# A two-stage logic tower on one core: the first block product by halves of the batch, and one pair of sums moved

## The chip, the cores and the metric

The kernel runs on one core of a Trainium2 chip. The metric is the device time of one execution in microseconds (us). Before the change the median of 3 runs is 537.64 us (537.47 to 538.33).

## What is computed

Eight embedding tables are read at 512 rows each (one id for each table and each of 512 batch rows), which gives e[512, 8, 1024]. The logic layer and the top network on it, in fp32:

```
t   = tanh(relu(e[:, not_idx] @ Wn1 + bn1) @ Wn2 + bn2)        # two fields
iv  = e with the two fields replaced by t
and_out = relu(concat(iv[:, a0], iv[:, a1]) @ Wa1 + ba1) @ Wa2 + ba2   # two pairs
or_out  = the same for one pair with Wo1, bo1, Wo2, bo2
z = (sum(and_out) + or_out + sum of the fields in no pair) / count
h = relu(concat(z, dense) @ W_top1 + b_top1)
h = relu(h @ W_top2 + b_top2)
y = h @ W_top3
```

Which fields are negated and paired comes as data (`not_idx`, `and_pairs`, `or_pairs`), so the kernel works out its row numbers on the chip.

## The kernel before, in words

Each fp32 matrix is split in two parts of type fp32r, hi and lo; a product of two tiles is three matmuls (`three`, lines 541 to 543: hi x hi, w_hi with x_lo, w_lo with x_hi). ScalarE makes the hi parts (a copy to fp32r; lines 726, 750, and 780 for the first tiles), VectorE the lo parts (a subtraction; lines 896, 907 and 909, and 991 for the first tiles). The splits live in rings of three tiles; a tile t holds two k blocks of 128 (two "halves", `half`), and `k_tile(n, i, p, half)` runs the four output blocks m of one half: 12 matmuls of 128 x 128 weights with 512 batch columns. So a tile is 24 matmuls.

The three large stages NOT1, NOT2 and AND handle two fields at once, in the manner of Strassen and Winograd: seven block products instead of eight, of sums of w blocks (`w_sum`, added up by DMA that POOL issues) and sums of x blocks (`make_t`, lines 925 to 934). In NOT1 the order is 0, 5, 1, 2, 3, 4, 6. A product ends in a set of four PSUM banks; there are two sets. `first_part(i)` (VectorE, line 958, two instructions) adds a set to the outputs of NOT1 and signals `parted`. `first_part(REST)` is the last use of the even set's content by NOT1 before product 6's; TensorE waits for it (`banks_free`) before the first product of NOT2. In VectorE's loop over tiles t (lines 1060 to 1081) an iteration holds, in this order: the sums for the product that ended three tiles back, `split_w(t)`, `split_x(t)`, `make_t(t + 1)`, `first_part(REST)` where its turn is, and `turn(...)` (line 970), a transpose of gathered rows in blocks of 32, which has its own list of due tiles (`turn_at`).

The start: SP loads the integers, then weight tiles. POOL makes the identity. VectorE turns the integers into row numbers (lines 974 to 985; `link` is a step whose end the next one waits for, `step` only counts it), POOL gathers the rows (line 457), first a half row for each of the four batch tiles (`rows_00`, signals `rows_in[0..3]`), then the other half rows of the first field (`rows_01`), then the second field (`rows_1`). TensorE runs filler transposes of the identity (`keep_warm`, line 557: 50, and 5, 5, 5, 12 behind the four tiles) and transposes each tile as it lands (`transpose_half`, line 552, four each, into the odd bank set). ScalarE and VectorE split each transposed tile of 128 batch rows straight from PSUM (`first_x`), for both k blocks pairs of the first product at once, and signal `x_hi_ready` and `x_ready`. When all four are split TensorE runs product 0: tile 0 (lines 602 and 603), 16 transposes of `rows_01`, tile 1 (608, 609), then product 5's first half (610), whose block m waits until ScalarE (m even, `first_act`) or VectorE (m odd, `first_dve`, lines 1053 and 1055) has copied bank m of product 0 out.

VectorE's own order there: the row numbers; `split_w(0)`, `split_w(1)`; `first_lo` for the four tiles (line 991); `field_rows_i` (999); some 40 small linked instructions that make row numbers of quarters, flags and weights of fields (lines 1002 to 1045, the last `mix_bias`, 1044); then it waits for 8 transposed tiles and copies the turned tiles 2 and 3 (`raw(1, 0, 2)`, line 995); then `split_w` and `split_x` for tiles 2 and 3, and the two bank copies. ScalarE's `split_x(2)` waits for that raw copy. The parts of `raw` on ScalarE are line 774, its bank copies line 791.

```python
for bt in range(BT):
    first_lo(bt)
dve.tensor_copy(field_rows_i[:, :, :], ids_f).then_inc(rows_ready, 1)
...
dve.wait_ge(transposed, 2 * BT)
raw(1, 0, 2)
for t in (2, 3):
    split_w(t)
    split_x(t)
dve.wait_ge(first_done, 2)
dve.tensor_copy(out_tiles(NOT1, 1, 0, 1, 1), banks(even(NOT1), 1, 1)).then_inc(first_dve, 1)
```

Of the kernel before, what the change touches and what calls it, by code (L numbers as in the profile page):

```python
# [13 lines left out]
SCRATCH = 4096  # L14
N_SLOTS = 8
WARM_UP = 50
WARM_MORE = (5, 5, 5, 12)
Q = 4
R = P // Q
RING = 3  # L20
# [28 lines left out]
def logic_tower(nc, dense, setup_ints, quarter_ids, table, Wn1, Wn2, Wa1, Wa2, Wo1, Wo2, Wt1, Wt2, bias_cols, out):  # L49
# [118 lines left out]
    with ExitStack() as ctx:  # L168
# [49 lines left out]
        def scratch(n, dt=F32):  # L218
            at, used_cols[0] = used_cols[0], used_cols[0] + n
            v = setup[:, at:at + n]  # L220
            return v if dt == F32 else v.bitcast(dt)

        N_INTS = N_SLOTS + NF + BT * NF
        ints_i = scratch(N_INTS, I32)
        ints_f = scratch(N_INTS)
        fields_f = ints_f[:, 0:N_SLOTS]
        first_f = ints_f[:, N_SLOTS:N_SLOTS + NF]
        ids_f = ints_f[:, N_SLOTS + NF:N_INTS].rearrange("p (t f) -> p t f", f=NF)
        field_no_i = scratch(NF, I32)
        field_no = scratch(NF)  # L230
        is_field = scratch(N_SLOTS * NF).rearrange("p (s f) -> p s f", s=N_SLOTS)
# [305 lines left out]
        def _(pe):  # L537
# [17 lines left out]
            def keep_warm(n):  # L555
                for _ in range(n):
                    pe.transpose(mm[:, even(NOT1), 0, 0:P], ident[:, :], ident[:, :])

            def k_tile(n, i, p, half):
                t = pair(n, i, p)  # L560
                if half == 0:
                    pe.wait_ge(w_ready, t + 1)
                    pe.wait_ge(x_ready, x_count(t))
                for m in range(KH):
                    if n == NOT1 and i == 5 and p == 0 and half == 0:
                        pe.wait_ge(first_dve if m % 2 else first_act, m // 2 + 1)
                    ins = three(mm[:, bank_set(n, i), m, :], t % RING, cols_of(half, m), x_hi[:, t % RING, half, :],
                                x_lo[:, t % RING, half, :], begins(n, i) and p == 0 and half == 0,
                                p == KP[n] - 1 and half == 1)
                    if n == NOT1 and i == 0 and p == 1 and half == 1 and m < KH - 1:  # L570
                        ins.then_inc(first_done, 1)
                if half == 1:
                    ins.then_inc(used, 1)

            def banks_free(n, i):
# [17 lines left out]

            pe.wait_ge(ident_made, 2)
            keep_warm(WARM_UP)
            for bt in range(BT):
                pe.wait_ge(rows_in[bt], 16)
                transpose_half(rows_00[:, bt, :], bt)
                keep_warm(WARM_MORE[bt])


            k_tile(NOT1, 0, 0, 0)
            k_tile(NOT1, 0, 0, 1)
            for bt in range(BT):
                pe.wait_ge(raw_act, 1 + bt // 2)
                pe.wait_ge(rows_in[BT + bt], 16)
                transpose_half(rows_01[:, bt, :], bt)
            k_tile(NOT1, 0, 1, 0)
            k_tile(NOT1, 0, 1, 1)
            k_tile(NOT1, 5, 0, 0)  # L610
            for bt in range(BT):
                if bt < 2:
# [269 lines left out]
        def _(dve):  # L882
# [79 lines left out]
            def turn(u):  # L962
# [3 lines left out]
                if slot >= 6:  # L966
# [6 lines left out]
            dve.wait_ge(numbered, 1)  # L973
            step(dve.tensor_copy(field_no, field_no_i))
            dve.wait_ge(ints_in, 16)
            link(dve.tensor_copy(ints_f, ints_i))
            step(dve.tensor_tensor(ids_f, ids_f, first_f.unsqueeze(1).to_broadcast([P, BT, NF]), ALU.add))
            link(dve.tensor_tensor(is_field, fields_f.unsqueeze(2).to_broadcast([P, N_SLOTS, NF]),
                                   field_no.unsqueeze(1).to_broadcast([P, N_SLOTS, NF]), ALU.is_equal))
            link(dve.tensor_tensor(picked, is_field[:, 0:2, :].unsqueeze(1).to_broadcast([P, BT, 2, NF]),  # L980
                                   ids_f.unsqueeze(2).to_broadcast([P, BT, 2, NF]), ALU.mult))
            link(dve.tensor_reduce(rows_f, picked, AX.X, ALU.add))
            dve.tensor_scalar(rows_i[:, :, 0:1], rows_f[:, :, 0:1], 2.0, None, ALU.mult).then_inc(rows_ready, 1)
            dve.tensor_scalar(rows_i[:, :, 1:2], rows_f[:, :, 0:1], 2.0, 1.0, ALU.mult, ALU.add)
            dve.tensor_copy(rows_i[:, :, 2:3], rows_f[:, :, 1:2]).then_inc(rows_ready, 1)
            split_w(0)
            split_w(1)

# [8 lines left out]
            for bt in range(BT):  # L997
                first_lo(bt)
            dve.tensor_copy(field_rows_i[:, :, :], ids_f).then_inc(rows_ready, 1)

            NS = N_SLOTS - 2
            dve.wait_ge(q_ids_in, 16)
# [57 lines left out]
            for t in range(4, W_OR):  # L1060
                if t == 26:
                    reg.update(load_regions(dve))
                over = ends(t - RING)
                if over and over[0] == NOT1 and over[1] in (1, 2, 3, 4, 6):
                    first_part(over[1])
                elif over and over[0] != NOT1 and over[1] in (3, 4, 5):
                    part(*over)
                if t == 4:
                    make_t(5)
                split_w(t)  # L1070
                split_x(t)
                if t == 4:
                    dve.wait_ge(transposed, 4 * BT)
                    raw(1, 1, 2)
                elif t + 1 < W_OR:
                    make_t(t + 1)
                if ends(t - RING - 1) == (NOT1, 4):
                    first_part(REST)
                if t in turn_at:
                    turn(turn_at[t])  # L1080
# [163 lines left out]
```

## Time and profile before

| | |
|---|---|
| median of 3 runs | 537.64 us (537.47 to 538.33) |
| the profiled execution | 537.35 us |
| its span | 535.5 us |
| TensorE matmul busy | 528.9 us, 99% of the span, 2381 matmuls |
| VectorE busy | 396.4 us, 74% |
| ScalarE busy | 229.5 us, 43% |
| POOL busy | 241.2 us, 45% |
| DMA | 95.64 MB, mean 179 GB/s |
| granted TensorE clock | 1.00 throughout |

In the rows below PE is TensorE's matmuls, PEld its weight loads, DVE VectorE, ACT ScalarE, POOL GpSimd. Matmuls are pipelined: the length of one (390 ns) is longer than the distance between two, so the pace is read from starts. A row of a line of time may hold several instructions in a row (x4), with the time from the first one's start to the last one's end. L541 is line 541 of the kernel before.

### The profile page before, as it was taken

What the parts mean: (1) busy time and instruction counts of PE and PEld (TensorE: products, weight loads), DVE (VectorE), ACT (ScalarE), POOL (GpSimd) and SP (SyncE); (2) the same over time, 40 slices, a digit from 0 to 9 for tenths busy, and PEclk for the clock granted to TensorE, in tenths of its full rate; (3) what the DMA queues carried; (4) which work ended last, traced back from release to release, by engine and by line L of the source; (5) the groups of instructions that cost most, each with busy time, mean ns of one, the idle gap of its engine ahead of it and who ended that gap; (6) DMA issues with size and microseconds to landing.
All of it is one profiled execution on the core that took longest, in us unless ns stands there. A gap on an engine that the chain in (4) does not pass through costs nothing.

```text
span 535.5 us, 6124 instructions
## 1 busy us (share of the span) xinstructions
PE 528.9 (99%) x2381; PEld 437.7 (82%) x2381; DVE 396.4 (74%) x376; ACT 229.5 (43%) x253; POOL 241.2 (45%) x195
## 2 busy tenths in 40 slices
PE   8999999899999999999999999999999999999998
PEld 8888888788888888888888888888888888888885
DVE  4869799985878798755968887867873994694742
ACT  3536345564558443535354454223232623222422
POOL 5363818048425885572543857455452640000000
DMA  6996879378495887775553545879875789432200
GB/s 181 339 275 101 157 221 220 96 129 186 122 293 170 192 177 143 149 137 106 156 159 120 178 138 159 312 255 302 304 279 195 241 293 248 137 118 80 80 0 1
DMA packets 38048, 95.64 MB, mean 179 GB/s; under 512 B 4534, under 2 KB 5174, under 8 KB 38018
## 3 DMA queue, kind: packets, MB, share of 16 engines
q0 software_dynamic: 20480, 54.74, 40.7%
q1 hardware_dynamic: 17250, 40.40, 23.1%
q8 instruction: 19, 0.31, 0.2%
q10 hardware_dynamic: 288, 0.09, 0.1%
q14 instruction: 11, 0.09, 0.1%
HBM read 93.12 MB, written 2.10 MB: 178 GB/s over the span
## 4 chain that ended last, share of the span: by engine, by line
PE 93%; DVE 4%; DMA 1%; POOL 1%; ACT 1%; issue 0%; DVEq 0%; ACTq 0%
PE mm L541 31%; PE mm L542 30%; PE mm L543 30%; PE mm L552 1%; DVE acc L958 1%; POOL fld L457 1%; DMA fld<-table,rows_i 1%; DVE w_lo L896 1%; DVE x_lo L907 0%; DVE x_lo L909 0%; DMA fld<-setup_ints 0%; DVE fld L970 0%; PE mm L706 0%; DVE fld L995 0%; DVE acc L925 0%
## 5 line engine op out<-in xcount | busy, mean ns | idle before, releaser
L541 PE MATMUL mm<-x_hi,w_hi 128*128 128x512 f32 x744 | 290.2, 390 | 2.2 <-DVE acc L958 1.6
L543 PE MATMUL mm<-x_hi,w_lo 128*128 128x512 f32 x744 | 289.5, 389 | 0.0
L542 PE MATMUL mm<-x_lo,w_hi 128*128 128x512 f32 x744 | 289.5, 389 | 0.0
L541 PEld LDWEIGHTS mm<-x_hi,w_hi 128*128 128x128 f32 x744 | 139.7, 188 | 32.6 <-DVE acc L958 2.0
L543 PEld LDWEIGHTS mm<-x_hi,w_lo 128*128 128x128 f32 x744 | 139.7, 188 | 28.9
L542 PEld LDWEIGHTS mm<-x_lo,w_hi 128*128 128x128 f32 x744 | 139.7, 188 | 28.7
L457 POOL DMA_INDIRECT nat<-table,quarter_rows x96 | 130.9, 1363 | 62.0 <-DVE fld L970 34.6
L726 ACT ACTIVATE w_hi<-w_ring 128x1024 fp32r<-128x1024 f32 x69 | 73.1, 1062 | 181.1 <-PE mm L543 174.7
L896 DVE TENSOR_TENSOR w_lo<-w_ring,w_hi 128x1024 fp32r<-128x1024 f32 x69 | 84.1, 1218 | 71.8 <-ACT w_hi L726 71.8
L457 POOL DMA_INDIRECT fld<-table,field_rows_i x32 | 45.8, 1432 | 47.6 <-DVE fld L1098 34.8
L726 ACT ACTIVATE w_hi<-w_sum 128x1024 fp32r<-128x1024 f32 x24 | 25.5, 1062 | 64.0 <-PE mm L543 48.2
L970 DVE STREAM_TRANSPOSE fld<-nat 128x1024 f32<-128x1024 f32 x24 | 51.6, 2149 | 0.0
L896 DVE TENSOR_TENSOR w_lo<-w_sum,w_hi 128x1024 fp32r<-128x1024 f32 x24 | 29.2, 1215 | 27.3 <-ACT w_hi L726 27.3
L750 ACT ACTIVATE x_hi<-fld 128x1024 fp32r<-128x1024 f32 (+1 forms) x40 | 41.9, 1049 | 7.2 <-DVE fld L934 3.2
L909 DVE TENSOR_TENSOR x_lo<-fld,x_hi 128x1024 fp32r<-128x1024 f32 x30 | 36.6, 1221 | 1.6 <-ACT x_hi L750 1.4
L476 POOL DMA_DIRECT2D w_sum<-Wn x12 | 15.6, 1296 | 47.5 <-DVE w_lo L896 28.0
L1098 DVE SCALAR_TENSOR_TENSOR fld<-fld,rem_e 128x1024 f32<-128x1024 f32 x28 | 34.7, 1279 | 0.5 <-DMA fld<-table,field_rows_i 0.5
L476 POOL DMA_DIRECT2D w_sum<-Wa x12 | 15.5, 1351 | 15.5 <-DVE w_lo L896 11.2
L770 ACT ACTIVATE acc<-acc,bias 128x512 f32<-128x512 f32 x24 | 15.3, 709 | 1.4 <-DVE acc L944 1.4
L907 DVE SCALAR_TENSOR_TENSOR x_lo<-fld,x_hi 128x1024 fp32r<-128x1024 f32 x10 | 12.2, 1222 | 4.3 <-ACT x_hi L750 4.3
L457 POOL DMA_INDIRECT fld<-table,rows_i x12 | 12.5, 1038 | 6.2 <-issue 3.3
L958 DVE TENSOR_TENSOR acc<-mm,acc 128x1024 f32<-128x1024 f32 x12 | 14.1, 1222 | 1.5 <-PE mm L543 1.4
(111 smaller groups left out, 300.6 us busy)
## 6 DMA issues: line engine op xcount, KB each, us to landing
w_ring<-Wa SPq DMA_DIRECT2D x24, 512.0 KB, 4.2
w_ring<-Wo SPq DMA_DIRECT2D x24, 512.0 KB, 4.6
w_ring<-Wn SPq DMA_DIRECT2D x16, 512.0 KB, 4.7
w_sum<-Wn POOLq DMA_DIRECT2D x12, 512.0 KB, 5.8
w_sum<-Wa POOLq DMA_DIRECT2D x12, 512.0 KB, 6.1
w_ring<-Wt SPq DMA_DIRECT2D x5, 512.0 KB, 3.4
w_sum<-Wn SPq DMA_DIRECT2D x4, 512.0 KB, 6.1
w_ring<-Wn POOLq DMA_DIRECT2D x4, 512.0 KB, 10.0
```

The costliest lines, as they stand in the source:

```text
L457: pool.indirect_dma_start(rows, None, tab, bass.IndirectOffsetOnAxis(ap=index, axis=0)).then_inc(signal, 16)
L476: pool.dma_start(as_pair(w_sum[:, c, :]), weight_block(n, mh, kh, p), accum_op=ALU.add).then_inc(chain_added[c], 16)
L541: pe.matmul(bank, wh, xh, start=first, stop=False, skip_group_check=True)
L542: pe.matmul(bank, wh, xl, start=False, stop=False, skip_group_check=True)
L543: return pe.matmul(bank, wl, xh, start=False, stop=last, skip_group_check=True)
L726: act.activation(w_hi[:, t % RING, :], w_source(t), ACT.Copy).then_inc(w_hi_ready, 1)
L750: act.activation(flat(x_hi[:, t % RING, :, :]), src, ACT.Copy, scale=sign).then_inc(x_hi_ready, 1)
L896: dve.tensor_tensor(w_lo[:, t % RING, :], w_source(t), w_hi[:, t % RING, :].bitcast(F32), ALU.subtract).then_inc(w_ready, 1)
L909: dve.tensor_tensor(lo, src, hi, ALU.subtract).then_inc(x_ready, 1)
L958: dve.tensor_tensor(to, banks(even(NOT1) if i == REST else bank_set(NOT1, i), 2 * h, 2), to if i in (3, 4, 6) else s, ALU.add if i in (3, ...
L970: dve.transpose(to.rearrange("p k (g r) -> p g k r", g=Q), nat[:, u % 2, :].rearrange("p (g c k) -> p g k c", g=Q, k=KT)).then_inc(turned, 1)
L1098: dve.scalar_tensor_tensor(rem_sum[:, bt, :], rem_rows[:, bt, :], rem_e[:, f:f + 1], rem_sum[:, bt, :], ALU.mult, ALU.add).then_inc(rem_us ...
```

## The change

It has three parts.

1. TensorE runs product 0 in two halves of the batch (`first_tile`, 256 columns a matmul). The first half (batch tiles 0 and 1) starts when two tiles are split; the transposes of tiles 2 and 3 stand between its pieces. `first_tile(p, half, part)` is a tile's k block on one half of the batch. The 16 transposes of `rows_01` stand behind the second half's tile 0. The fillers behind tiles 2 and 3 go, 12 stand behind tile 1.
2. `first_part(REST)` stands one tile earlier in VectorE's loop (at t = 14 instead of 15), ahead of that tile's `turn`.
3. In the setup the integers are not copied as a whole; the sums read them directly, the match of the field and the product with the row numbers is one instruction, and the second field's rows are worked out behind the first's. The copy of the first rows and the comparison `is_field` over 64 elements move behind `field_rows_i`.

```diff
--- before.py
+++ after.py
@@ -14,7 +14,7 @@
 SCRATCH = 4096
 N_SLOTS = 8
 WARM_UP = 50
-WARM_MORE = (5, 5, 5, 12)
+WARM_MORE = (5, 12)
 Q = 4
 R = P // Q
 RING = 3
@@ -220,12 +220,12 @@
             v = setup[:, at:at + n]
             return v if dt == F32 else v.bitcast(dt)
 
-        N_INTS = N_SLOTS + NF + BT * NF
-        ints_i = scratch(N_INTS, I32)
-        ints_f = scratch(N_INTS)
-        fields_f = ints_f[:, 0:N_SLOTS]
-        first_f = ints_f[:, N_SLOTS:N_SLOTS + NF]
-        ids_f = ints_f[:, N_SLOTS + NF:N_INTS].rearrange("p (t f) -> p t f", f=NF)
+        ints_i = scratch(N_SLOTS + NF + BT * NF, I32)
+        first_i = ints_i[:, N_SLOTS:N_SLOTS + NF]
+        ids_i = ints_i[:, N_SLOTS + NF:N_SLOTS + NF + BT * NF].rearrange("p (t f) -> p t f", f=NF)
+        fields_f = scratch(N_SLOTS)
+        first_f = scratch(NF)
+        ids_f = scratch(BT * NF).rearrange("p (t f) -> p t f", f=NF)
         field_no_i = scratch(NF, I32)
         field_no = scratch(NF)
         is_field = scratch(N_SLOTS * NF).rearrange("p (s f) -> p s f", s=N_SLOTS)
@@ -567,9 +567,21 @@
                     ins = three(mm[:, bank_set(n, i), m, :], t % RING, cols_of(half, m), x_hi[:, t % RING, half, :],
                                 x_lo[:, t % RING, half, :], begins(n, i) and p == 0 and half == 0,
                                 p == KP[n] - 1 and half == 1)
-                    if n == NOT1 and i == 0 and p == 1 and half == 1 and m < KH - 1:
+                if half == 1:
+                    ins.then_inc(used, 1)
+
+            def first_tile(p, half, part):
+
+                cols = slice(part * B // 2, (part + 1) * B // 2)
+                if half == 0:
+                    pe.wait_ge(w_ready, p + 1)
+                    pe.wait_ge(x_ready, BT // 2 * (part + 1))
+                for m in range(KH):
+                    ins = three(mm[:, even(NOT1), m, cols], p, cols_of(half, m), x_hi[:, p, half, cols],
+                                x_lo[:, p, half, cols], part == 0 and p == 0 and half == 0, p == 1 and half == 1)
+                    if part == 1 and p == 1 and half == 1 and m < KH - 1:
                         ins.then_inc(first_done, 1)
-                if half == 1:
+                if part == 1 and half == 1:
                     ins.then_inc(used, 1)
 
             def banks_free(n, i):
@@ -593,20 +605,30 @@
 
             pe.wait_ge(ident_made, 2)
             keep_warm(WARM_UP)
-            for bt in range(BT):
+            def first_half_row(bt):
                 pe.wait_ge(rows_in[bt], 16)
                 transpose_half(rows_00[:, bt, :], bt)
+
+            for bt in range(2):
+                first_half_row(bt)
                 keep_warm(WARM_MORE[bt])
 
 
-            k_tile(NOT1, 0, 0, 0)
-            k_tile(NOT1, 0, 0, 1)
+
+            first_tile(0, 0, 0)
+            first_half_row(2)
+            first_tile(0, 1, 0)
+            first_half_row(3)
+            first_tile(1, 0, 0)
+            first_tile(1, 1, 0)
+            first_tile(0, 0, 1)
+            first_tile(0, 1, 1)
             for bt in range(BT):
                 pe.wait_ge(raw_act, 1 + bt // 2)
                 pe.wait_ge(rows_in[BT + bt], 16)
                 transpose_half(rows_01[:, bt, :], bt)
-            k_tile(NOT1, 0, 1, 0)
-            k_tile(NOT1, 0, 1, 1)
+            first_tile(1, 0, 1)
+            first_tile(1, 1, 1)
             k_tile(NOT1, 5, 0, 0)
             for bt in range(BT):
                 if bt < 2:
@@ -973,16 +995,17 @@
             dve.wait_ge(numbered, 1)
             step(dve.tensor_copy(field_no, field_no_i))
             dve.wait_ge(ints_in, 16)
-            link(dve.tensor_copy(ints_f, ints_i))
-            step(dve.tensor_tensor(ids_f, ids_f, first_f.unsqueeze(1).to_broadcast([P, BT, NF]), ALU.add))
-            link(dve.tensor_tensor(is_field, fields_f.unsqueeze(2).to_broadcast([P, N_SLOTS, NF]),
-                                   field_no.unsqueeze(1).to_broadcast([P, N_SLOTS, NF]), ALU.is_equal))
-            link(dve.tensor_tensor(picked, is_field[:, 0:2, :].unsqueeze(1).to_broadcast([P, BT, 2, NF]),
-                                   ids_f.unsqueeze(2).to_broadcast([P, BT, 2, NF]), ALU.mult))
-            link(dve.tensor_reduce(rows_f, picked, AX.X, ALU.add))
-            dve.tensor_scalar(rows_i[:, :, 0:1], rows_f[:, :, 0:1], 2.0, None, ALU.mult).then_inc(rows_ready, 1)
-            dve.tensor_scalar(rows_i[:, :, 1:2], rows_f[:, :, 0:1], 2.0, 1.0, ALU.mult, ALU.add)
-            dve.tensor_copy(rows_i[:, :, 2:3], rows_f[:, :, 1:2]).then_inc(rows_ready, 1)
+            step(dve.tensor_copy(fields_f, ints_i[:, 0:N_SLOTS]))
+            link(dve.tensor_tensor(ids_f, ids_i, first_i.unsqueeze(1).to_broadcast([P, BT, NF]), ALU.add))
+            link(dve.scalar_tensor_tensor(picked[:, :, 0, :], field_no.unsqueeze(1).to_broadcast([P, BT, NF]),
+                                          fields_f[:, 0:1], ids_f, ALU.is_equal, ALU.mult))
+            link(dve.tensor_reduce(rows_f[:, :, 0], picked[:, :, 0, :], AX.X, ALU.add))
+            dve.tensor_scalar(rows_i[:, :, 0], rows_f[:, :, 0], 2.0, None, ALU.mult).then_inc(rows_ready, 1)
+            dve.tensor_scalar(rows_i[:, :, 1], rows_f[:, :, 0], 2.0, 1.0, ALU.mult, ALU.add)
+            link(dve.scalar_tensor_tensor(picked[:, :, 1, :], field_no.unsqueeze(1).to_broadcast([P, BT, NF]),
+                                          fields_f[:, 1:2], ids_f, ALU.is_equal, ALU.mult))
+            link(dve.tensor_reduce(rows_f[:, :, 1], picked[:, :, 1, :], AX.X, ALU.add))
+            dve.tensor_copy(rows_i[:, :, 2], rows_f[:, :, 1]).then_inc(rows_ready, 1)
             split_w(0)
             split_w(1)
 
@@ -997,6 +1020,9 @@
             for bt in range(BT):
                 first_lo(bt)
             dve.tensor_copy(field_rows_i[:, :, :], ids_f).then_inc(rows_ready, 1)
+            link(dve.tensor_copy(first_f, first_i))
+            link(dve.tensor_tensor(is_field, fields_f.unsqueeze(2).to_broadcast([P, N_SLOTS, NF]),
+                                   field_no.unsqueeze(1).to_broadcast([P, N_SLOTS, NF]), ALU.is_equal))
 
             NS = N_SLOTS - 2
             dve.wait_ge(q_ids_in, 16)
@@ -1074,7 +1100,7 @@
                     raw(1, 1, 2)
                 elif t + 1 < W_OR:
                     make_t(t + 1)
-                if ends(t - RING - 1) == (NOT1, 4):
+                if over == (NOT1, 4):
                     first_part(REST)
                 if t in turn_at:
                     turn(turn_at[t])
```

## Rows read from the trace of the kernel before

**Rows 1.** The page, busy time, share of the span and instructions of TensorE.

```profile
PE 528.9 (99%) x2381; PEld 437.7 (82%) x2381; DVE 396.4 (74%) x376; ACT 229.5 (43%) x253; POOL 241.2 (45%) x195
```

**Rows 2.** Waits of TensorE: us in total, times, longest us.

```profile
PE mm L541 <- DVE acc L958: 1.6, 1, 1.6
PE mm L541 <- DVE acc L1053: 0.5, 1, 0.5
```

**Rows 3.** Order of time to 15 us: start us, us, engine, line, operation.

```profile
1.62 7.40 PE L557 MATMUL mm<-ident 128*128 128x128 f32 x50 [1.62 <-POOL ident L453]
...
2.86 0.19 DVE L976 CAST fld<-fld 128x48 f32<-128x48 int32 x1 [1.69 <-DMA fld<-setup_ints]
...
4.42 1.18 POOL L457 DMA_INDIRECT fld<-table,rows_i  x1 [2.85 <-DVE rows_i L985]
...
9.89 0.65 PE L552 MATMUL mm<-ident,fld 128*128 128x128 f32 x4
...
10.37 0.71 PE L557 MATMUL mm<-ident 128*128 128x128 f32 x5
...
10.57 0.60 ACT L780 ACTIVATE x_hi<-mm 128x512 fp32r<-128x512 f32 x1 [0.43 <-PE mm L552]
11.20 0.69 DVE L991 TENSOR_TENSOR x_lo<-mm,x_hi 128x512 fp32r<-128x512 f32 x1 [0.34 <-ACT x_hi L780]
...
12.73 0.75 PE L552 MATMUL mm<-ident,fld 128*128 128x128 f32 x4
...
13.32 1.47 PE L557 MATMUL mm<-ident 128*128 128x128 f32 x12
...
14.15 0.69 DVE L991 TENSOR_TENSOR x_lo<-mm,x_hi 128x512 fp32r<-128x512 f32 x1 [0.72 <-ACT x_hi L780]
...
14.99 0.47 PE L541 MATMUL mm<-x_hi,w_hi 128*128 128x512 f32 x1 [0.20 <-DVE x_lo L991]
```

**Rows 4.** Order of time, VectorE's setup list and the copy behind it.

```profile
20.88 0.17 DVE L1033 TENSOR_TENSOR fld<-fld 128x8 f32<-128x8 f32 x1
21.08 0.17 DVE L1034 TENSOR_TENSOR fld<-fld 128x8 f32<-128x8 f32 x1
...
22.62 0.17 DVE L1044 SCALAR_TENSOR_TENSOR mix_bias<-bias 128x8 f32<-128x8 f32 x1 [0.15 <-DVE rem_t L1041]
...
23.11 1.22 DVE L995 COPY fld<-mm 128x1024 f32<-128x1024 f32 x1 [0.32 <-PE mm L552]
```

**Rows 5.** Order of time of TensorE near 20 us; then its busy time by stretch.

```profile
20.54 2.53 PE L552 MATMUL mm<-ident,fld 128*128 128x128 f32 x16
...
22.79 0.20 PEld L541 LDWEIGHTS mm<-x_hi,w_hi 128*128 128x128 f32 x1
...
22.91 0.19 PEld L542 LDWEIGHTS mm<-x_lo,w_hi 128*128 128x128 f32 x1
...
200.00:300.00 100.00, 100.00 (x443) 82.84 (x442) 74.24 (x60) 46.79 (x48) 52.11 (x40) 1.00 0.61 141
```

**Rows 6.** Order of time, 27 to 30 us: bank copies, and TensorE behind them.

```profile
27.29 1.19 ACT L791 ACTIVATE acc<-mm 128x512 f32<-128x512 f32 x2
...
28.93 0.69 DVE L1053 COPY acc<-mm 128x512 f32<-128x512 f32 x1
...
29.67 0.50 PE L541 MATMUL mm<-x_hi,w_hi 128*128 128x512 f32 x1 [0.47 <-DVE acc L1053]
```

**Rows 7.** Order of time near 98 us: VectorE's queue, then TensorE.

```profile
87.67 2.36 DVE L958 TENSOR_TENSOR acc<-mm,acc 128x1024 f32<-128x1024 f32 x2 [0.35 <-PE mm L543]
...
92.21 2.17 DVE L970 STREAM_TRANSPOSE fld<-nat 128x1024 f32<-128x1024 f32 x1
...
97.65 4.84 DVE L958 TENSOR_TENSOR acc<-mm,acc 128x1024 f32<-128x1024 f32 x4
...
98.13 0.39 PE L543 MATMUL mm<-x_hi,w_lo 128*128 128x512 f32 x1
...
100.08 0.50 PE L541 MATMUL mm<-x_hi,w_hi 128*128 128x512 f32 x1 [1.56 <-DVE acc L958]
```

## The prediction

> **What bounds the kernel now.** I read the page first: TensorE is busy for 528.9 of 535.5 us [rows 1], so only two things can change the time: how early its long stream of matmuls starts, and where it stands still. The list of waits by engine comes next. After the warm-up TensorE waits for others at two places that matter: 1.6 us for VectorE's line 958 and 0.5 us for VectorE's line 1053 [rows 2]. Then the order of time around both, and around the start. From about 30 us to 98 us and from 100 us to the end the stream has no gap, so what the start costs and what the wait at 98 us costs simply add up.
>
> The start [rows 3]: TensorE runs 50 filler transposes from 1.62 to 9.02 us, then turns the first half rows of the four batch tiles, with fillers between. The second tile's four transposes start at 9.89 us, ScalarE starts to split it at 10.57 (0.68 later), VectorE's low part starts at 11.20 (0.63 later) and ends at 11.89. The fourth tile comes at 12.73 us, its low part from 14.15 to 14.84, and the first product starts at 14.99, 0.15 us behind it. Until then TensorE does only fillers: that is what the change goes for.
>
> Behind it there is a second chain, which the page's shares hide. After the fourth low part VectorE works down its setup list, one small linked instruction after the other, and the last (line 1044) starts at 22.62 us; only then is it free for the copy of the next turned tiles (line 995), at 23.11 us, where the record says it waited for TensorE's transposes [rows 4]. So VectorE came there 0.3 to 0.4 us ahead of TensorE, no more. From that copy a fixed chain (copy, two splits of x, one of w, copy of a bank, lines 995, 909, 896, 909, 1053) leads to 29.67 us, where TensorE gets bank 1 for product 5 and the gapless stream begins [rows 6].
>
> **Setup with fewer links.** Before, the integers are there at 2.86 us and the first gather is issued at 4.42 [rows 3]. Of five linked steps at 0.21 to 0.26 us one goes, and one (the copy) is no longer waited for before the next: I estimate 0.35 us. It costs and gains nothing: TensorE cannot turn tile 0 before the 50 fillers end, at 9.02 us, and turned it without a wait; tiles 2 and 3 are wanted later than before. The cover is the filler transposes.
>
> **First product by halves.** TensorE now needs only two tiles' low parts. The 12 fillers behind tile 1 start at 10.37 and take 12 x 0.109 = 1.31 us, to 11.68; the low part ends at 11.89; with the same 0.15 us the first half matmul starts at 12.04, instead of 14.99.
>
> The pitch of a matmul with 256 columns is not in the trace. Full ones stand 0.226 us apart (443 in 100 us, at a granted clock of 1.00, the higher level of 2.4 GHz) [rows 5]; transposes with 128 columns stand 0.109 apart ((1.47 - 0.27)/11, with 0.27 for the length of one) [rows 3]; two weight loads start 0.12 us apart where nothing holds them (22.79 and 22.91) [rows 5]. So a half costs between 0.109 and 0.226 us; I take 0.12, next to half a full one (0.113) and to the spacing of the loads, and keep both ends. TensorE's own work for the product becomes 96 x 0.12 = 11.5 us instead of 48 x 0.227 = 10.9. The Trainium skill ("TensorE: Matmul & The Clock Gate", section Back-to-back issue gap) gives 262 cycles for 256 columns, which would be 0.109 us; the start of the next paragraph would come 0.26 us earlier by it, and the spacing of full matmuls here (0.226, where it gives 0.216) speaks for a little more.
>
> Time of the fourth tile: 12.04 + 12 x 0.12 = 13.48, transposes of tile 2 take 0.48 (9.89 to 10.37), another 12 halves to 15.40, then tile 3's transposes. They started at 12.73 before, and its data have long landed. Its low part starts at 15.40 + 0.68 + 0.63 = 16.71, **2.56 us later** than 14.15. The whole setup list of VectorE stands behind that low part, and the change adds two linked steps to it: the copy of the first rows (0.21, the spacing at 20.88 and 21.08 [rows 4]) and the comparison over 64 elements (0.26, as the same step cost at the start), 0.47 us together. VectorE is free not at 22.71 (0.08 before the end of line 1044, as its instructions overlap) but at 22.71 + 2.56 + 0.47 = 25.74 us. TensorE meanwhile: tile 3 turned 15.88, 48 more halves to 21.64, the 16 transposes (1.9 us, without the gap of 2.53 before [rows 5]) to 23.6, the last 24 halves to 26.5. So the transposes are no longer what the copy waits for; VectorE is. It starts the copy at 25.74 instead of 23.11: **+2.63 us**. The chain behind it is the same work in the same order, so bank 1 comes free at 29.67 + 2.63 = 32.3 us. TensorE stands idle from 26.5 until ScalarE has copied bank 0 (its first copy ended near 27.9, now 30.5), works 0.7 us and waits again. All that it won at the start is lost in that hole. The other queues: ScalarE's raw copies come behind its fourth split at 16.7 and are done near 18.5, before the transposes want the banks at 21.6; POOL and the weight loads on SP are released by gathers and splits that are earlier or as late relative to the stream as before, and gain slack with it. The fourth signal to POOL's queue (a wait for the quarter rows) comes about 3 us later, but POOL reaches that wait only after all gathers of the start and the first sums of w.
>
> **The sums w next to C22's.** Before, line 958's pair for REST stands behind two splits, a turn of 2.17 us (92.21) and the sum of the next chain, and comes at 97.65; TensorE, last started at 98.13, is due at 98.36 and starts at 100.08 [rows 7]. That is 1.72 us, and 0.10 more since the first matmul after a stop has 0.33 us to the next. Now the pair stands at the turn's old place, 92.21, ends near 94.5, and the turn and splits move back 2.3 us: the second tile of the new product is split by 94.5 + 2.1 + 2.3 = 98.9, and wanted 24 matmuls behind 98.36, near 103.8. What is late next is the pair of four sums at 97.65 (product 6), which ends at the old time, 102.4, and is wanted at 109. So the whole stop goes: **-1.82 us**.
>
> **Sum** against the profiled execution (537.35 us, with 535.5 in the span): 537.35 + 2.63 - 1.82 = 538.16. The median of the runs is 0.29 above that execution, so 538.45, say **538.5 us**, 0.16% over 537.64. A measurement of this kernel can tell 0.2%, 1.07 us, from no change.
>
> **Rivals.**
> A, the forecast: 538.5, with 537.9 to 539.2 for the unknowns (pitch 0.109 gives 0.26 less, 0.14 gives 0.5 more; steps of the setup 0.2 either way). Chance 0.44.
> B, as A, and the clock falls in the hole. TensorE would be idle for about 4 us at 26.5 and nearly so until 32.3. The trace has no such hole, and the granted clock reads 1.00, but the first 50 fillers show a price: 49 spacings took 7.13 us where 49 x 0.109 is 5.34, 1.8 us for a start from rest [rows 3]. Then 540.3; if it stays low twice as long, 542. It decides from the length of the hole: the longest idle time now is 1.6 us and costs 0.1 us. Chance 0.30. The same page of the Trainium skill (section Part 1: The HAM clock gate) says that the clock halves after the engine has been idle and returns only after sustained work; by that rule the hole at 26.5 us is a risk that the bare idle time understates, and the start of this trace agrees.
> C, the halves cost as much as full ones (0.226): the product takes 21.7 us, TensorE ends it near 36.7, and comes to bank 1 of product 5 at 37.4 instead of 29.67; with the 1.8 back, +5.9: 543.5. The rows on loads speak against it. 0.04.
> D, the other sign: VectorE's setup list is not in the way. If its 8.5 us [rows 3, 4] hold waits for others that are over by then, or its steps go faster beside an idle POOL, the copy waits for the transposes alone, from about 23.6, +0.5 us, and the time is 537.64 + 0.5 - 1.8 = 536.3. It decides where the list is over 2 us shorter; its steps stand evenly 0.2 us apart, each linked to the last, which speaks against it. 0.11.
> E, the stop at 98 us stays or finds another cause (TensorE comes to the first product of the stage NOT2 and waits for the second tile's split, put back by 2.3 us): 537.64 + 2.6 = 540.3. The 5 us of slack speak against it. 0.05.
> F, the two terms just cancel, or the change does little of what it says: 537.2 to 537.9. 0.06.
>
> **Numbers.** Faster: D, 0.11. Same: F and some three quarters of A, whose middle is 0.8 us over and whose border is 1.07: 0.38. Slower: the rest of A, B, C and E: 0.51. The range 537.2 to 541.0 holds A, B, E and F and leaves out C, D and the doubled B.
>
> **What would show it.** Right: first half matmul near 12.0 us; halves 0.12 us apart; fourth low part near 16.7; VectorE's setup ending near 25.8 and line 995's copy started at once, with no wait for TensorE; a hole on TensorE of some 4 us from 26.5 and its restart near 32.3; no wait at the start of NOT2's first product; matmul spacing of 0.227 behind 32.3 (0.45 for a stretch there would be B). Wrong: a copy at 23.6 that waited for transposes (D), matmuls of product 5 before 30 us, or a stop near 98 to 102 us (E).

## The result: slower by 0.55%, 540.58 us

The changed kernel takes 540.58 us (median of 6 runs, 539.35 to 541.50); the kernel before took 537.32 in the same series. The ratio is 1.0055, with a 95% interval of 1.0038 to 1.0071: slower, by 3.3 us. The time lies in the stated range; the forecast value, 538.5, does not describe what happened, the rival B (540.3) does. The profiled execution is the quickest of the six, 539.35 us with a span of 537.5, 2.0 us over the profiled one before; what the other five spent more is in no profile. Two executions far off the rest, 3064.79 us of the kernel before and 1380.94 us of a kernel below, are left out of the ratios.

Page of the changed kernel, its busy times and the granted clock in 40 slices:

```profile
PE 529.4 (98%) x2419; PEld 440.1 (82%) x2419; DVE 397.0 (74%) x379; ACT 229.6 (43%) x253; POOL 245.5 (46%) x195
...
PEclk9979999999999999999999999999999999999999
```

The row of clocks did not exist on the page before, since nothing was below full. Here the third slice (27 to 40 us) is lower. Busy time is as before to 0.5 us, although 38 more matmuls are recorded (48 from the halves, less 10 fillers): of the 2.0 us between the two profiles 1.5 are idle time of TensorE, and 0.5 are busy time, in which slower matmuls stand against fewer fillers. The waits of TensorE in the changed kernel (us in total, times, longest):

```profile
PE mm L541 <- DVE w_lo L918: 4.0, 1, 4.0
PE mm L557 <- POOL ident L453: 1.6, 1, 1.6
PE mm L541 <- DVE x_lo L1014: 0.2, 1, 0.2
```

Both rows of [rows 2] are gone, the stop at 98 us with them, and one new wait of 4.0 us stands there. The order of time shows where (changed kernel; lines are its own: 1014 is 991 before, 1018 is 995, 1070 is 1044, 1079 is 1053, 813 is 791):

```profile
10.04 1.47 PE L557 MATMUL mm<-ident 128*128 128x128 f32 x12
11.70 0.36 PE L541 MATMUL mm<-x_hi,w_hi 128*128 128x256 f32 x1 [0.19 <-DVE x_lo L1014]
...
16.45 0.69 DVE L1014 TENSOR_TENSOR x_lo<-mm,x_hi 128x512 fp32r<-128x512 f32 x1 [1.23 <-ACT x_hi L802]
17.14 0.17 DVE L1023 CAST fld<-fld 128x8 f32<-128x8 int32 x1
17.34 0.23 DVE L1024 TENSOR_TENSOR fld<-fld 128x64 f32<-128x64 f32 x1
...
25.34 0.17 DVE L1070 SCALAR_TENSOR_TENSOR mix_bias<-bias 128x8 f32<-128x8 f32 x1 [0.15 <-DVE rem_t L1067]
25.42 1.22 DVE L1018 COPY fld<-mm 128x1024 f32<-128x1024 f32 x1
...
26.06 0.28 PE L543 MATMUL mm<-x_hi,w_lo 128*128 128x256 f32 x1
...
28.97 1.22 DVE L918 TENSOR_TENSOR w_lo<-w_ring,w_hi 128x1024 fp32r<-128x1024 f32 x1
...
29.59 1.06 ACT L813 ACTIVATE acc<-mm 128x512 f32<-128x512 f32 x2
...
30.32 0.77 PE L541 MATMUL mm<-x_hi,w_hi 128*128 128x512 f32 x1 [3.98 <-DVE w_lo L918]
31.24 0.68 DVE L1079 COPY acc<-mm 128x512 f32<-128x512 f32 x1
31.98 0.80 PE L541 MATMUL mm<-x_hi,w_hi 128*128 128x512 f32 x1
```

The first product starts 3.3 us earlier than before and its last matmul starts at 26.06. But the fourth low part comes at 16.45, 2.30 later than [rows 3] have it; the list runs behind it; and line 1018 starts at 25.42 with no wait for TensorE in its record, where the same copy waited 0.32 us in [rows 4]. TensorE stands still until 30.32. The profile names line 918 as releaser, but the split of w that ends at 30.2 is that of tile 3, which this matmul does not need; the one of tile 2 had been signalled before. What it needed and what ended at 30.2 too is ScalarE's copy of bank 0 (line 813, the first of two in 1.06 us). Then the clock (busy time by stretch of the changed kernel, 1 us each; the third number from the right is the granted clock):

```profile
27.00:28.00 1.00, 0.00 (x0) 0.00 (x0) 0.94 (x2) 1.00 (x2) 0.36 (x1) 1.00 0.80 299
28.00:29.00 1.00, 0.00 (x0) 0.00 (x0) 1.00 (x2) 1.00 (x2) 1.00 (x2) 0.70 0.31 96
...
33.00:34.00 1.00, 1.00 (x4) 0.81 (x3) 0.00 (x0) 0.00 (x0) 0.69 (x2) 0.50 1.05 174
...
36.00:37.00 1.00, 1.00 (x11) 1.00 (x10) 0.00 (x0) 0.21 (x1) 0.08 (x1) 1.00 1.09 262
```

It fell from 2.4 to 1.2 GHz near 28.4 us, about 2 us after TensorE's last matmul, and came back near 35.1. In between, from 32.57 to 35.13 us, the matmuls start 0.43 us apart instead of 0.23. From the matmul that gets bank 1 to the next transposes it takes 3.67 us (31.98 to 35.65) where the kernel before took 2.20 (29.67 to 31.87): 1.47 us.

### The profile page after: what moved, and what is told of

Read it like the earlier page. It is cut to its first block, busy times and chain, and to the rows that moved or that the text cites. A ratio compares the mean times of both kernels' runs of the same rounds, so it can differ in the third digit from the quotient of the medians.

```text
span 537.5 us, 6206 instructions
## 1 busy us (share of the span) xinstructions
PE 529.4 (98%) x2419; PEld 440.1 (82%) x2419; DVE 397.0 (74%) x379; ACT 229.6 (43%) x253; POOL 245.5 (46%) x195
## 4 chain that ended last, share of the span: by engine, by line
PE 96%; DVE 2%; ACT 1%; issue 0%; POOL 0%; POOLq 0%; DVEq 0%; ACTq 0%
PE mm L541 31%; PE mm L543 31%; PE mm L542 31%; PE mm L557 1%; PE mm L552 1%; PE mm L728 0%; DVE x_lo L1014 0%; DVE x_lo L931 0%; ACT x_hi L802 0%; DVE w_lo L918 0%; DVE fld L1018 0%; ACT x_hi L772 0%; DVE fld L1033 0%; DVE fld L1035 0%; PE mm L701 0%
## 5 line engine op out<-in xcount | busy, mean ns | idle before, releaser
L541 PE MATMUL mm<-x_hi,w_hi 128*128 128x512 f32 (+1 forms) x760 | 294.2, 387 | 4.2 <-DVE w_lo L918 4.0
L542 PE MATMUL mm<-x_lo,w_hi 128*128 128x512 f32 (+1 forms) x760 | 293.0, 386 | 0.0
L543 PE MATMUL mm<-x_hi,w_lo 128*128 128x512 f32 (+1 forms) x760 | 293.0, 386 | 0.0
L541 PEld LDWEIGHTS mm<-x_hi,w_hi 128*128 128x128 f32 x760 | 143.3, 189 | 34.1 <-DVE w_lo L918 4.1
L543 PEld LDWEIGHTS mm<-x_hi,w_lo 128*128 128x128 f32 x760 | 143.2, 188 | 28.7
L542 PEld LDWEIGHTS mm<-x_lo,w_hi 128*128 128x128 f32 x760 | 143.4, 189 | 28.4
L457 POOL DMA_INDIRECT nat<-table,quarter_rows x96 | 132.8, 1384 | 64.4 <-DVE fld L992 37.7
L457 POOL DMA_INDIRECT fld<-table,field_rows_i x32 | 49.2, 1537 | 41.8 <-DVE fld L1124 34.7
L772 ACT ACTIVATE x_hi<-acc 128x1024 fp32r<-128x1024 f32 x14 | 14.7, 1048 | 1.7 <-DVE acc L947 1.2
```

The lines of the kernel that those rows point to most:

```text
L457: pool.indirect_dma_start(rows, None, tab, bass.IndirectOffsetOnAxis(ap=index, axis=0)).then_inc(signal, 16)
L541: pe.matmul(bank, wh, xh, start=first, stop=False, skip_group_check=True)
L542: pe.matmul(bank, wh, xl, start=False, stop=False, skip_group_check=True)
L543: return pe.matmul(bank, wl, xh, start=False, stop=last, skip_group_check=True)
L772: act.activation(flat(x_hi[:, t % RING, :, :]), src, ACT.Copy, scale=sign).then_inc(x_hi_ready, 1)
```

## Experiments

Two measures are used: the ratio of the runs to the kernel before, and in the profile the distance from the first tile's transposes (8.86 us before, the end of the 50 fillers) to the 16 transposes behind product 5's first quarter (31.87 before): 23.01 us. The two ends, in the kernel before and in the changed one:

```profile
31.87 2.09 PE L552 MATMUL mm<-ident,fld 128*128 128x128 f32 x16
...
35.65 2.07 PE L552 MATMUL mm<-ident,fld 128*128 128x128 f32 x16
```

In the changed kernel the distance is 35.65 - 8.53 = 27.12. It is free of the warm-up, whose end varied from 8.47 to 9.79 us between the profiled executions of this study. With the whole product it is not free of the gathers: there the first product starts 5.2 to 6.4 us behind the first tile's transposes, as the fourth tile lands.

**REST alone.** In the kernel before:

```diff
-                if ends(t - RING - 1) == (NOT1, 4):
+                if over == (NOT1, 4):
```

> The kernel before with the pair for REST alone moved one tile earlier. Theory: TensorE's stop at 98 us (1.72 us and 0.1 for the restart) goes and nothing takes its place, ratio to the kernel before 0.9966, about 535.5 us; no wait of TensorE on the line of the sums is left. Rival (the turn and the splits put back by 2.3 us come late elsewhere): a new wait of TensorE between 98 and 130 us, and 536.5 to 537.5 us.

Measured: 0.9966 (0.9953 to 0.9979), 535.29 us; distance 23.07. TensorE has no wait behind 30 us:

```profile
PE mm L552 <- DMA fld<-table,rows_i: 0.5, 1, 0.5
PE mm L541 <- DVE acc L1053: 0.5, 1, 0.5
```

The theory's number exactly; nothing took the stop's place.

**REST taken back** in the changed kernel (the same edit, reversed).

> The changed kernel with the pair for REST at its old place. Theory (the two parts add up): 1.8 us over the changed kernel, 542.4 us for its median 540.6, with the stop of 1.6 us back in front of the first product of the second stage. Rival (the later start gives VectorE room there, so that the move was worth nothing in the changed kernel): no stop, 540.6 us.

Measured: 1.0095 (1.0080 to 1.0110), 542.14 us, with a wait of 1.6 us for the pair of sums. Against the changed kernel that is 0.40%, 2.1 us (expected 1.8), and the distance, 27.10, is the changed kernel's. The parts add up, and all that the change loses is lost in its first and third parts. The end of the list moved by 2.72 us (22.62 to 25.34), of which 2.30 came with the fourth low part and 0.42 with the steps that the third part put into the list; no run has the halves without the third part.

**The hole filled.** In the changed kernel, behind the last `first_tile`:

```diff
             first_tile(1, 1, 1)
+            pe.wait_ge(raw_act, 3)
+            for _ in range(36):
+                pe.transpose(mm[:, odd(NOT1), 0, 0:P], ident[:, :], ident[:, :])
```

> The changed kernel with 36 filler transposes (about 3.9 us) behind the first product, into a bank that ScalarE has copied out. Theory (hole by the late list, then the clock at half): the fillers end just before bank 0 is free, the restart stays at 31.9 to 32.3 us, the granted clock stays 1.00, and the whole loss to the clock goes: 537.3 + 2.3 - 1.8 = 537.8 us, spread over the runs under 1 us. Rival (the clock's fall costs little, the rest of the loss is elsewhere): 539.5 to 540.6 us as the changed kernel.

Measured: 1.0026 (1.0014 to 1.0038), 538.94 us.

```profile
27.02 4.09 PE L634 MATMUL mm<-ident 128*128 128x128 f32 x36
31.22 0.47 PE L541 MATMUL mm<-x_hi,w_hi 128*128 128x512 f32 x1
...
32.89 0.50 PE L541 MATMUL mm<-x_hi,w_hi 128*128 128x512 f32 x1 [0.74 <-DVE acc L1082]
```

The clock stayed at 1.00, the restart lies where it was (21.85 us behind the first tile's transposes, 21.79 in the changed kernel), and the distance is 35.07 - 9.37 = 25.70. So the clock costs 27.12 - 25.70 = 1.42 us in these two profiles and about 1.6 us in the ratios (1.0055 and 1.0026, from two series). What is left over the kernel before, 25.70 - 23.01 = 2.69 us, is the hole, less what was won ahead of it. The median is 1.1 us over the expected 537.8, and the runs spread over 1.6 us where under 1 was expected. The profile has a wait of 0.5 us in the mix stage (told of below) and a warm-up that ended 0.5 us later than the one before; whether the other runs had the same is open.

**The list later.** In the changed kernel VectorE's list from `paired` to `mix_bias` stands behind the two bank copies:

```diff
-            link(dve.tensor_reduce(paired, is_field[:, 2:N_SLOTS, :].rearrange("p s f -> p f s"), AX.X, ALU.max))
...
             dve.tensor_copy(out_tiles(NOT1, 1, 0, 3, 1), banks(even(NOT1), 3, 1)).then_inc(first_dve, 1)
+            link(dve.tensor_reduce(paired, is_field[:, 2:N_SLOTS, :].rearrange("p s f -> p f s"), AX.X, ALU.max))
...
             dve.wait_ge(transposed, 3 * BT)
```

> The changed kernel with the second part of VectorE's setup list (from the reduce for paired to mix_bias, 4.6 us) behind the two bank copies. Theory (the list behind the fourth low part holds the raw copy back): VectorE is free at 20.9 us, the copy starts with the end of the transposes near 23.5, TensorE's idle time falls from 4.0 to about 2 us, the granted clock stays 1.00, bank 1 comes free near 30.1: 537.3 + 0.4 - 1.8 = 535.9 us. Rival (the transposes or the loads of tiles 2 and 3 set the restart, not the list): restart near 32 us and a time within 0.5 us of the changed kernel's.

Measured: 1.0010 (0.9997 to 1.0023), 537.46 us, range 536.66 to 540.04; distance 25.14.

```profile
24.79 1.22 DVE L1018 COPY fld<-mm 128x1024 f32<-128x1024 f32 x1 [2.62 <-PE mm L552]
...
29.69 0.47 PE L541 MATMUL mm<-x_hi,w_hi 128*128 128x512 f32 x1 [2.07 <-DVE w_lo L918]
...
31.36 0.80 PE L541 MATMUL mm<-x_hi,w_hi 128*128 128x512 f32 x1 [0.73 <-DVE acc L1046]
```

Its clock, third number from the right:

```profile
30.00:31.00 1.00, 0.62 (x3) 0.19 (x1) 1.00 (x2) 0.04 (x1) 0.70 (x2) 1.00 0.72 172
31.00:32.00 1.00, 0.65 (x2) 0.55 (x3) 1.00 (x3) 0.00 (x0) 1.00 (x1) 0.50 0.97 176
```

Now the copy waits for TensorE again (2.62 us), as predicted for a list that is out of the way. The first wait fell from 4.0 to 2.1 us. But the expectation of a full clock failed, and with it the expected 535.9 us: the clock fell here as well, at 31.0 us, in the second wait, and its mean was under 1.00 in all 12 runs. A hole of 2.1 us, some 0.9 us of work and a part of another wait of 0.7 us stood before the fall. The profiled execution, 539.52 us, is one of the long ones: its warm-up ended last of all, and it waited 0.9 us in the mix stage.

**The list later, and 20 fillers** (2.2 us) in that hole.

> The changed kernel with the list's second part later and 20 filler transposes (2.2 us) in the shorter hole. Theory (the spread of the kernel with the list later, 536.7 to 540.0, is the clock falling in some runs only): all runs together within 1 us, clock 1.00, bank 1 free 21.6 us behind the first tile's transposes, 537.4 + 0.8 - 1.8 = 536.4 us. Rival (the spread is from the gathers or loads, not from the clock): spread over 2 us with a clock of 1.00.

Measured: 0.9993 (0.9983 to 1.0002), 536.77 us, range 536.14 to 537.59, clock 1.00 in all; distance 33.31 - 9.57 = 23.74.

```profile
27.22 2.35 PE L634 MATMUL mm<-ident 128*128 128x128 f32 x20
...
31.12 0.51 PE L541 MATMUL mm<-x_hi,w_hi 128*128 128x512 f32 x1 [0.73 <-DVE acc L1049]
```

The second wait is still there, and the clock stays. The spread fell from 3.4 to 1.5 us, but the clock had fallen in all runs without the fillers: the theory's "in some runs only" was wrong, and how much of the spread came from the clock is not shown, since one execution of each was profiled and the kernel before spreads over 2.0 to 2.3 us in these series too. The clock is worth 25.14 - 23.74 = 1.40 us in this pair of profiles, as before, and 0.9 us by the ratios (1.0010 and 0.9993). The list is worth 25.70 - 23.74 = 1.96 us, with full clock on both sides. What remains is 0.73 us over the kernel before: the transposes, which end later than in it.

**The transposes earlier**: on top of the list later, the 16 transposes stand ahead of `first_tile(0, 1, 1)`.

> The changed kernel with the list's second part behind the bank copies and the 16 transposes one quarter of the product earlier (36 half matmuls remain behind them instead of 24). Theory (the chain from the transposes' end to bank 1 sets the restart): transposes end 1.2 us earlier against tile 0's, bank 1 free near 20.2 us behind the first tile's transposes (20.8 in the kernel before), idle time 1 us and 0.7 us, the clock stays 1.00 in most runs: 537.4 - 0.6 - 1.8 = 535.0 us. Rival (the data of the other half rows are not there so early): a wait of TensorE for the gather in front of the transposes, and a time over 535.8.

Measured: 0.9970 (0.9957 to 0.9982), 535.40 us; distance 22.30, clock 1.00, waits of 0.6 and 0.7 us. The theory holds, 0.4 us over the expected 535.0; 23.74 - 22.30 = 1.44 us come from 12 half matmuls moved behind the transposes.

**The bank copies first, whole product.** In the kernel before, with REST moved, on VectorE and likewise on ScalarE:

```diff
-            for t in (2, 3):
-                split_w(t)
-                split_x(t)
+            split_w(2)
+            split_x(2)
             dve.wait_ge(first_done, 2)
             dve.tensor_copy(out_tiles(NOT1, 1, 0, 1, 1), banks(even(NOT1), 1, 1)).then_inc(first_dve, 1)
...
+            split_w(3)
+            split_x(3)
```

> The kernel before with the pair for REST moved and with the four bank copies of product 0 ahead of the splits of tile 3, on ScalarE and VectorE; the first product stays whole. Theory (TensorE's 0.5 us at bank 1 comes from VectorE's order): the wait goes, since bank 1 is copied near 28.0 us; 0.6 us under the kernel with REST moved alone (535.3), 534.7 us. Rival (the splits of tile 3 then come late): a new wait in front of product 5's second tile, 535.3 us or more.

Measured: 0.9954 (0.9940 to 0.9967), 534.70 us. The wait at bank 1 is gone, as expected; distance 31.39 - 8.53 = 22.86. It is only 0.21 us under that of REST alone, as TensorE waited 1.1 us for gathers in this profile and 0.5 in that one; the 0.6 us stand in the ratios.

**The bank copies first in the changed kernel**, its list where it is.

> The changed kernel with the bank copies ahead of tile 3's splits, the list left where it is. Theory (the list holds the raw copy, and the clock falls in the hole behind it): the hole ends when tile 2's x is split, 2.9 us behind the product's end instead of 4.1, and there is no second wait at bank 1; the clock still falls (mean 0.994 to 0.997). Without the clock 1.8 us less than the changed kernel's hole, so 538.3 to 539.3 us against 540.6. Rival (hole and list are not what costs): 540 us or more.

Measured: 1.0017 (1.0002 to 1.0032), 538.25 us, distance 34.37 - 9.31 = 25.06.

```profile
29.95 0.70 PE L541 MATMUL mm<-x_hi,w_hi 128*128 128x512 f32 x1 [2.82 <-DVE x_lo L932]
```

One hole of 2.8 us, now for x of tile 2, as expected (the time is 0.05 us under the range named), and a clock that reads 0.997. It fell at about 30.0 us, just as work began again.

**Both**: list later, transposes earlier, copies first.

> As the kernel with the transposes a quarter earlier, and the bank copies ahead of tile 3's splits. Theory (the halves do win their 2 us at the start if nothing behind them is late): no hole at the end of product 0 over 0.5 us, product 5 starts some 17.8 us behind the first tile's transposes (19.5 in the kernel before), clock 1.00: 537.4 - 2.6 - 1.8 = 533.0 us. Rival (halves give nothing beyond what the order of the copies gives): 534.7 us, as the whole product with the copies first.

Measured: 0.9950 (0.9936 to 0.9964), 534.39 us; distance 29.61 - 9.19 = 20.42. The halves did win 2.6 us at the start, but the expected 533.0 was missed by 1.4 us: over the whole product with copies first (distance 22.86, 2.44 more) only 0.3 us showed in the time, which is within the intervals. The rival's 534.7 is nearer. The profile shows where the rest went:

```profile
35.17 0.17 DVE L1081 SCALAR_TENSOR_TENSOR mix_bias<-bias 128x8 f32<-128x8 f32 x1 [0.15 <-DVE rem_t L1078]
35.26 1.22 DVE L1019 COPY fld<-mm 128x1024 f32<-128x1024 f32 x1
...
41.12 1.22 DVE L1019 COPY fld<-mm 128x1024 f32<-128x1024 f32 x1
...
42.44 0.47 PE L541 MATMUL mm<-x_hi,w_hi 128*128 128x512 f32 x1 [0.58 <-issue]
...
435.58 0.47 PE L541 MATMUL mm<-x_hi,w_hi 128*128 128x512 f32 x1 [0.97 <-DVE x_lo L1149]
```

At 35.26 the raw copy stands behind the moved list, although its transposes had ended at 31.7. From there VectorE works without a pause to the next raw copy, at 41.12 us, which ends at 42.34; product 1 uses the banks that this copy frees (`banks_free` waits for it), and its first matmul starts 0.10 us later. In the mix stage VectorE is behind with the remaining fields' rows, and a split of x is late. Between starts of matmuls the two stops cost 0.74 and 1.13 us, and the warm-up ended 0.66 us later than in the profile of the copies first: together 2.5 us, which takes up the 2.44.

**The list at tile 8**, and the weighting of the negated fields four tiles later in the mix stage, on top of both.

> The kernel with halves, early transposes and copies first, its list's second part moved on to tile 8's iteration, where VectorE waited 2.7 us, and the weighting of the two negated fields four tiles later in the mix stage. Theory (the kernel with both gave back 0.6 us at 42.4 us and up to 1.0 us near 437 us, both for a late x split on VectorE): both waits go, 534.4 - 1.0 = 533.4 us. Rival (the given-back time is taken by the loads): a new wait of TensorE for tile 4 or 5, and 534.2 us or more.

Measured: 0.9931 (0.9917 to 0.9945), 533.76 us, 3.6 us under the kernel before. The wait in the mix stage is gone; the one at 42.7 us stayed:

```profile
42.67 0.47 PE L541 MATMUL mm<-x_hi,w_hi 128*128 128x512 f32 x1 [0.49 <-issue]
```

It ends again 0.10 us behind VectorE's third raw copy (41.35 to 42.57 us), but the list is no longer what holds that copy: VectorE had stood idle for 3.3 us ahead of the split before it, and ScalarE for 5.9 us, until a sum of w landed and its split began at 37.98. A late load took the list's place, as the rival had it for the cause, though the time came out under the rival's 534.2. The wait in the mix stage (0.5 to 1.0 us) was in four profiles (the hole filled, the list later, REST taken back, both) and absent from the others, so one profile without it does not prove the later weighting to be what removed it. Among the transposes that were moved forward this profile also has a wait of 0.4 us for a gather, which the profiles of the two other kernels with early transposes do not have.

**The links alone**, on the kernel before.

> The kernel before with the setup part of the change alone. With the whole product the first matmul does wait for the fourth gathered tile, so this is not sure to be nothing: the first gather is issued 0.3 us earlier. Theory: up to 0.3 us may come earlier at the first product, but the list behind it is 0.47 us longer and was only 0.3 us ahead of the copy, so the restart at bank 1 moves by less than 0.2 us either way: ratio 1.000, within 0.001. Rival (the links are worth what they save on the chain to the first matmul): 0.3 us or more faster, ratio 0.9994 or less.

Measured: 0.9999 (0.9990 to 1.0008): no difference. The profile shows more than that:

```profile
6.84 0.95 POOL L457 DMA_INDIRECT fld<-table,rows_i  x1 [0.30 <-issue]
...
14.06 0.47 PE L541 MATMUL mm<-x_hi,w_hi 128*128 128x512 f32 x1 [0.20 <-DVE x_lo L992]
...
28.77 0.50 PE L541 MATMUL mm<-x_hi,w_hi 128*128 128x512 f32 x1 [0.73 <-DVE acc L1057]
```

With the whole product the fourth gathered tile is waited for, and in this execution it came 0.9 us earlier, because the first gather started 0.36 us earlier and the third was issued in 0.95 us (1.72 before). The gain did not show in the median; in the changed kernel the tile is wanted late anyhow.

## Why the prediction was right in its range and wrong in its value

- **What bounds the kernel**: right. The list, 0.3 us ahead of the copy, was the thing to find, and it became the bound.
- **Links**: in the changed kernel the tiles were there before they were wanted (no wait of TensorE for a gather), as forecast. "Costs and gains nothing" is what the median shows for them alone, though the profile shows that they can bring the fourth tile earlier where it is waited for.
- **Half matmuls**: 0.12 us apart as taken; their number makes TensorE's work 0.6 us longer. The Trainium skill ("TensorE: Matmul & The Clock Gate", section Back-to-back issue gap) gives 262 cycles for 256 columns, an estimate of 0.109 us at 2.4 GHz. The trace has 0.01 more for each.
- **Start**: forecast 12.04, measured 11.70, because the 50 fillers ended 0.33 us earlier. I took their end as fixed. It isn't, and the halves put it on the path.
- **Hole**: forecast +2.63 us to the copy and a hole from 26.5; measured +2.31, or +2.64 against the first tile's transposes, and a hole of 4.0 us. Bank 1 came free at 31.9 us, forecast 32.3 with a warm-up that ended 0.33 us later. With full clock the distance grew by 2.69. The experiments with the list later show the list's share, 1.96 us.
- **REST**: forecast -1.82; measured -0.34%, 1.8 us, alone.
- **What failed: the choice between A and B in the step on the rivals.** B was the same hole with the clock falling in it; I gave it 0.30 and A 0.44, and the forecast value and the share of "slower", 0.51, followed. The clock was below 1.00 in every run of the changed kernel. The evidence at hand was one cold start and no hole over 1.6 us, and I weighed the hole of 4 us, which the sum itself gave, too low. The Trainium skill ("TensorE: Matmul & The Clock Gate", section Part 1: The HAM clock gate) says that the clock halves after the engine has been idle. The trace of the changed kernel agrees: 0.50 behind its hole, to 35.1 us. B's price, 1.8 us, was a little high for the two pairs of profiles (1.42 and 1.40), and the ratios of the same pairs give about 1.6 and 0.9. The sum without the clock, 538.2 to 538.5, is what the filled hole gave within its interval (537.32 x 1.0026 = 538.7).

In one line: 2.7 us lost by the hole, some 1.5 lost to the clock behind it, 1.8 won at REST, 2.4 in all; the measured 3.3 us has an interval from 2.0 to 3.8, which holds it.

## What to carry to other kernels

Before an engine's start is moved forward, look at each queue that stands between its new start and its next wait: here a list of small instructions that had been hidden by 0.3 us was tied to the last of four inputs, and bringing TensorE forward put that input back by 2.3 us. Work gained at the front is worth something only if what TensorE needs next is also earlier, which here took the list later, the transposes earlier and the bank copies first, and even then 0.3 us over the whole product with the same copies first was all that showed. Holes of 2.1 to 4.0 us cost more than their length here, as the clock fell; fillers in two of them gave that part back.

## What the runs showed of the hardware

- The granted clock fell with holes of 2.1 us (followed by some 0.9 us of work and a wait of 0.7), 2.8 and 4.0 us, in every run that the ratios use of the kernels that have them, and in none of the kernel with waits of 0.6 and 0.7 us; the cost was 1.4 us in two pairs of profiles. One of 20 executions of the kernel before in the first series (538.99 us) also reads 0.997; it was not profiled, so what it waited for is open.
- The first tile's transposes, behind the same 50 fillers, started at 8.47 to 9.79 us in the profiled executions. With the halves the first product follows them by 3.2 us each time (8.53 to 11.70, 9.79 to 12.96), so the whole of this spread is handed on.
- The third gather's issue took 0.95 us in six of the thirteen profiles and 1.70 to 1.96 in seven. It begins about when VectorE begins two subtractions of SBUF operands. The changed kernel, then the kernel before:

```profile
6.89 0.95 POOL L457 DMA_INDIRECT fld<-table,rows_i  x1 [0.31 <-issue]
...
7.06 2.52 DVE L918 TENSOR_TENSOR w_lo<-w_ring,w_hi 128x1024 fp32r<-128x1024 f32 x2 [2.60 <-ACT w_hi L748]
```

```profile
6.88 2.49 DVE L896 TENSOR_TENSOR w_lo<-w_ring,w_hi 128x1024 fp32r<-128x1024 f32 x2 [2.61 <-ACT w_hi L726]
...
7.20 1.72 POOL L457 DMA_INDIRECT fld<-table,rows_i  x1 [0.31 <-issue]
```

The seven long ones began 0.09 to 0.35 us behind the first subtraction and all ended 2.04 to 2.05 us behind its start, some 0.8 us behind its end; the six short ones began ahead of it or up to 0.03 us behind. So a gather that comes just too late looks held until the subtraction is over. The Trainium skill ("GPSIMD Engine Reference", section 8. Key points) says that GpSimd shares its SBUF interfaces with VectorE and contends with instructions that have two SBUF inputs. The long third gathers agree with it; the fourth gather of the changed kernel, issued in 0.96 us from 8.14 us on, beside the same subtractions, was not slowed.
